# A round of an image's build put ahead of a contraction on TensorE, and a final norm spread over three engines

**Profile.** One profiled execution on the slowest core, in us unless ns is written; L12 is line 12 of the kernel. 1 busy time (PEld: TensorE's weight loads), 2 busy tenths in 40 slices (PEclk: granted clock), 3 DMA queues, 4 the chain that ended last, 5 costly groups with the idle time before them and its releaser, 6 DMA issues.

```text
span 311.0 us, 6907 instructions
## 1 busy us (share of the span) xinstructions
PE 263.2 (85%) x2773; PEld 149.0 (48%) x2773; DVE 199.6 (64%) x617; ACT 139.3 (45%) x231; POOL 98.7 (32%) x96
## 2 busy tenths in 40 slices
PE   0479999879999889999989769899999899978850
PEld 0137656657867234333424324455555555634640
DVE  0048887965786846776586885236666566875486
ACT  1014111034532840324224226899898989603510
POOL 8727246104342600000010014205551456320055
PEclk9999999999999999999999996999999999999995
DMA  7999800000000000000010000010001000200401
GB/s 210 303 264 232 202 0 2 2 2 2 6 2 1 0 2 0 2 0 0 3 19 0 9 12 1 3 12 12 2 0 19 4 2 3 90 20 25 121 22 39
DMA packets 12307, 12.83 MB, mean 41 GB/s; under 512 B 8378, under 2 KB 10173, under 8 KB 12147
## 3 DMA queue, kind: packets, MB, share of 16 engines
q1 hardware_dynamic: 11040, 9.81, 13.2%
q10 hardware_dynamic: 803, 2.13, 2.1%
q0 software_dynamic: 432, 0.45, 0.9%
HBM read 12.15 MB, written 0.69 MB: 41 GB/s over the span
## 4 chain that ended last, share of the span: by engine, by line
PE 53%; DVE 22%; ACT 9%; issue 7%; DMA 4%; SPq 2%; POOL 1%; ACTq 1%; POOLq 0%; DVEq 0%
PE ps L247 49%; ACT SP_ L561 4%; DMA xP<-in_patches_dram 3%; DVE mx L778 2%; DVE up_sb L956 2%; DVE stat L636 2%; DVE up_sb L961 2%; SPq L296 1%; DVE mx L777 1%; PE ps L1543 1%; ACT SP_ L488 1%; DVE mv L642 1%; SPq L292 1%; DVE yrec L804 1%; ACT more L561 1%
## 5 line engine op out<-in xcount | busy, mean ns | idle before, releaser
L330 POOL TENSOR_TENSOR rstd<-rstd,mhalf 96x4 f32<-96x4 f32 (+1 forms) x17 | 20.3, 1195 | 116.6 <-DVE rstd L647 116.3
L503 ACT ACTIVATE up_sb<-ps 128x384 f32<-128x384 f32 (+1 forms) x44 | 21.5, 491 | 50.3 <-PE ps L247 49.6
L247 PE MATMUL ps<-TA,w 64*128 64x384 f32 (+1 forms) x176 | 39.5, 531 | 4.0 <-DVE up_sb L956 2.0
L381 POOL TENSOR_TENSOR up_sb<-xP 128x1152 f32<-128x1152 f32 x14 | 29.4, 2122 | 38.8 <-DVE mT L1016 28.0
L561 ACT ACTIVATE SP_<-ps 128x1152 f32<-128x1152 f32 x34 | 36.9, 1128 | 5.5 <-PE ps L247 5.5
L247 PE MATMUL ps<-RH,LQ_ 102*128 102x384 bf16 x150 | 32.2, 340 | 3.1 <-ACT SP_ L561 0.9
L247 PE MATMUL ps<-SP_,c 128*32 128x192 f32 x528 | 27.0, 339 | 0.1
L961 DVE TENSOR_TENSOR up_sb<-up_sb,ps 128x384 f32<-128x384 f32 (+1 forms) x33 | 18.3, 554 | 11.9 <-PE ps L247 6.1
L247 PE MATMUL ps<-up_sb,c 128*64 128x192 f32 (+1 forms) x176 | 24.0, 352 | 2.1 <-DVE up_sb L961 2.0
L247 PE MATMUL ps<-idb 128*128 128x512 bf16 x95 | 23.5, 380 | 0.6 <-DMA c<-in_c_dram 0.6
L247 PEld LDWEIGHTS ps<-TA,w 64*128 64x128 f32 (+1 forms) x176 | 13.1, 181 | 18.1 <-issue 6.3
(11 more groups left out here) (253 smaller groups left out, 480.9 us busy)
## 6 DMA issues: line engine op xcount, KB each, us to landing
LQ_<-in_rep_dram SPq DMA_DIRECT2D x8, 576.0 KB, 19.5
SP_<-in_experts_dram SPq DMA_DIRECT2D x12, 97.0 KB, 2.0
w<-in_w_dram ACTq DMA_DIRECT2D x1, 1105.5 KB, 11.9
c<-in_c_dram SPq DMA_DIRECT2D x1, 917.0 KB, 16.4
more<-in_experts_dram SPq DMA_DIRECT2D x1, 812.0 KB, 4.2
xP<-in_patches_dram SPq DMA_DIRECT2D x3, 256.0 KB, 4.3
xP<-in_patches_dram ACTq DMA_DIRECT2D x3, 256.0 KB, 8.1
out_dram<-Y SPq DMA_DIRECT2D x8, 48.0 KB, 1.6
```

Of the source, the lines that this page charges most:

```text
L247: return nc.tensor.matmul(out_, lhsT, rhs, start=start, stop=stop, **k)
L330: nc.gpsimd.tensor_tensor(part, part, mhalf[:, 0:tiles], ALU.pow).then_inc(S["rstd"], 1)
L381: nc.gpsimd.tensor_tensor(pool_sums[k].rearrange("p j (s n) -> p j s n", s=2), kb[:, b * N:(b + 1) * N].unsqueeze(1).unsqueeze(1).to_broad ...
L503: nc.scalar.activation(silu[0:rows, m % 2, :], ps[0:rows, 3 * (m % 2), 0:CW], ACT.Silu).then_inc(S["silu"], 1)
```

**Starting point.**

- median of 3 runs: 314.87 us (313.96 to 316.6)
- the profiled execution's own time: 312.9 us
- its span: 311.0 us
- busy: TensorE matmul / VectorE / ScalarE / GpSimd: 263.2 / 199.6 / 139.3 / 98.7 us
- mean granted TensorE clock: 0.975 of full speed

**Reference program.**

```python
def _L1_attn_ref(inputs, Wt, Wx, bh, Wa, ba):
    q = jnp.einsum('bld,du->blu', inputs, Wt)
    k = jnp.einsum('bld,ud->blu', inputs, Wx)
    beta = jnp.tanh(q[:, :, None, :] + k[:, None, :, :] + bh)      # 32 units
    alpha = jnp.einsum('bqku,u->bqk', beta, Wa[:, 0]) + ba[0]
    a = jax.nn.softmax(alpha, axis=-1)
    return jnp.einsum('bqk,bkd->bqd', a, inputs)

def _L1_ffn_ref(x, Wr, br, W1, b1, W2, b2, gamma, beta):
    ...                       # two experts chosen for each image, weights w_dense
    h = jax.nn.gelu(jnp.einsum('nd,edf->enf', xf, W1) + b1[:, None, :], approximate=False)
    y = jnp.einsum('enf,efd->end', h, W2) + b2[:, None, :]
    out = jnp.einsum('ne,end->nd', w_dense, y).reshape(B, S, D)
    return _layer_norm(out + x, gamma, beta)

h = h + _L1_attn_ref(_layernorm(h), ...)
h = h + _L1_ffn_ref(_layernorm(h), ...)
```

**Patch.** In `image(b)` the call `build(b, 2)` now stands ahead of `contract(b - 1, RND - 2)`. In the expert layer, `scale_experts(2)` and `scale_experts(3)` move from ahead of the first pair's norm to behind the statistics of pairs 0 and 1. For pairs 0 to 2 the mean is subtracted on VectorE in one instruction, the multiplication by the inverse root goes to ScalarE (four Copy instructions with a scale), gamma and the final sum to GpSimd. GpSimd takes the roots of pairs 0 and 1 ahead of the first final sum. The last pair goes image by image: its two products have a bank and a semaphore step each, and so have its statistics, roots, final sums and stores.

```diff
--- before.py
+++ after.py
@@ -108,7 +108,7 @@
 
             "z4", "fT_mm", "fT", "msum", "rl_mm", "rl_max", "rl_exp", "ld_mm", "r2max", "r2exp", "p_less", "e2exp",
             "wd", "z5", "hb", "dg", "idx", "wk_mm", "wbc", "wdT_mm", "b2w", "b2_mm", "zb", "take_mm", "w1s", "w2s", "e1_mm", "gelu",
-            "o_mm", "y_mean", "y_unit", "y_out", "y_last")}
+            "o_mm", "y_mean", "y_norm", "y_unit", "y_out", "y_last")}
 
 
         w64 = sb("w64", [128, NW64])
@@ -294,15 +294,16 @@
                     skip_runtime_bounds_check_because="a column's number of the NE compared")
                 for k in range(2):
                     sp.dma_start(PICK[:, b - 2, k, :], experts_d[:, bass.ds(pick[k] * ET, ET)]).then_inc(S[f"ld_pair{b // 2}"], 16)
-            for g in range(PAIRS):
-                if g < PAIRS - 1:
-                    sp.wait_ge(S["y_out"], g + 1)
-                else:
-                    sp.wait_ge(S["y_last"], 1)
+            for g in range(PAIRS - 1):
+                sp.wait_ge(S["y_out"], g + 1)
                 for i in range(2):
                     sp.dma_start(out[2 * g:2 * g + 2, i * P:(i + 1) * P, :].rearrange("b p d -> p b d"),
                                  Y[:, 4 * g + i:4 * g + 4:2, :]).then_inc(S["st_out"], 16)
-            sp.wait_ge(S["st_out"], 32 * PAIRS)
+            for i in range(2):
+                sp.wait_ge(S["y_last"], i + 1)
+                sp.dma_start(out[B - 2 + i].rearrange("(t p) d -> p t d", t=2), Y[:, NT - 4 + 2 * i:NT - 2 + 2 * i, :]
+                             ).then_inc(S["st_out"], 16)
+            sp.wait_ge(S["st_out"], 32 * (PAIRS - 1) + 32)
 
 
         @block.gpsimd
@@ -399,16 +400,22 @@
 
             def last_sum(g):
                 t = slice(4 * g, 4 * g + 4)
-                pool.wait_ge(S["y_mean"], g + 1)
-                pool.wait_ge(S["rstd"], ROOT["y"] + g + 1)
-                nc.gpsimd.tensor_tensor(Y[:, t, :], Y[:, t, :], bc(rstd[:, t], D), ALU.mult).then_inc(S["y_unit"], 1)
+                pool.wait_ge(S["y_norm"], g + 1)
+                nc.gpsimd.tensor_tensor(Y[:, t, :], Y[:, t, :], c("gamma")[0:P].unsqueeze(1).to_broadcast([P, 4, D]), ALU.mult
+                                        ).then_inc(S["y_unit"], 1)
                 pool.wait_ge(S["y_unit"], g + 1)
                 nc.gpsimd.tensor_tensor(Y[:, t, :], Y[:, t, :], H[:, t, :], ALU.add).then_inc(S["y_out"], 1)
 
-            for g in range(PAIRS - 1):
-                inv_root("y", g, rstd)
-                last_sum(g)
-            inv_root("y", PAIRS - 1, rstd)
+            inv_root("y", 0, rstd)
+            inv_root("y", 1, rstd)
+            last_sum(0)
+            inv_root("y", 2, rstd)
+            last_sum(1)
+            for i in range(2):
+                pool.wait_ge(S["var"], ROOT["y"] + PAIRS + i)
+                part = rstd[:, NT - 4 + 2 * i:NT - 2 + 2 * i]
+                nc.gpsimd.tensor_tensor(part, part, mhalf[:, 0:2], ALU.pow).then_inc(S["rstd"], 1)
+            last_sum(2)
 
 
         @block.scalar
@@ -607,6 +614,12 @@
 
             for g in range(PAIRS):
                 gelus(g)
+            for g in range(PAIRS - 1):
+                act.wait_ge(S["y_mean"], g + 1)
+                act.wait_ge(S["rstd"], ROOT["y"] + g + 1)
+                for t in range(4 * g, 4 * g + 4):
+                    last = nc.scalar.activation(Y[:, t, :], Y[:, t, :], ACT.Copy, scale=rstd[:, t:t + 1])
+                last.then_inc(S["y_norm"], 1)
 
 
         @block.vector
@@ -1134,8 +1147,7 @@
             dve.wait_ge(S["b2_mm"], 1)
             z4 = Z[:, :, :].rearrange("p (b t) d -> p b t d", t=2)
             V_.tensor_tensor(z4, z4, bank(6, P, B, D).unsqueeze(2).to_broadcast([P, B, 2, D]), ALU.add).then_inc(S["zb"], 1)
-            for g in range(1, PAIRS):
-                scale_experts(g)
+            scale_experts(1)
             dve.wait_ge(S["zb"], 1)
             dve.wait_ge(S["z5"], PAIRS)
 
@@ -1144,22 +1156,41 @@
                 V_.tensor_tensor(Y[:, 4 * g:4 * g + 4, :], Z[:, 4 * g:4 * g + 4, :], bank(6 + g % 2, P, 4, D), ALU.add
                                  ).then_inc(S["fo"], 1)
 
-            for g in range(PAIRS):
+            for g in range(PAIRS - 1):
                 with_residual(g)
                 dve.wait_ge(S["fo"], g + 1)
                 seen(stats(Y, g))
                 seen(moments(g))
                 variance(g)
-                for t in range(4 * g, 4 * g + 4):
-                    last = V_.scalar_tensor_tensor(Y[:, t, :], Y[:, t, :], mv[:, t, 0:1], c("gamma")[0:P],
+                if g < 2:
+                    scale_experts(g + 2)
+                t = slice(4 * g, 4 * g + 4)
+                V_.tensor_tensor(Y[:, t, :], Y[:, t, :], bc(mv[:, t, 0], D), ALU.subtract).then_inc(S["y_mean"], 1)
+
+            for i in range(2):
+                tiles = range(NT - 4 + 2 * i, NT - 2 + 2 * i)
+                t = slice(tiles[0], tiles[1] + 1)
+                dve.wait_ge(S["o_mm"], PAIRS + i)
+                V_.tensor_tensor(Y[:, t, :], Z[:, t, :], bank((7, 4)[i], P, 2, D), ALU.add).then_inc(S["fo"], 1)
+                dve.wait_ge(S["fo"], PAIRS + i)
+                for a in tiles:
+                    last = V_.bn_stats(stat[:, a, :], Y[:, a, :])
+                seen(marked(last))
+                for a in tiles:
+                    last = V_.bn_aggr(mv[:, a, :], stat[:, a, :])
+                seen(marked(last))
+                V_.tensor_scalar(rstd[:, t], mv[:, t, 1], 1e-5, None, ALU.add).then_inc(S["var"], 1)
+            dve.wait_ge(S["hb"], 2)
+            for i in range(2):
+                tiles = range(NT - 4 + 2 * i, NT - 2 + 2 * i)
+                for a in tiles:
+                    last = V_.scalar_tensor_tensor(Y[:, a, :], Y[:, a, :], mv[:, a, 0:1], c("gamma")[0:P],
                                                    ALU.subtract, ALU.mult)
-                last.then_inc(S["y_mean"], 1)
-            dve.wait_ge(S["hb"], 2)
-            dve.wait_ge(S["y_mean"], PAIRS)
-            dve.wait_ge(S["rstd"], ROOT["y"] + PAIRS)
-            for t in range(NT - 4, NT):
-                last = V_.scalar_tensor_tensor(Y[:, t, :], Y[:, t, :], rstd[:, t:t + 1], H[:, t, :], ALU.mult, ALU.add)
-            last.then_inc(S["y_last"], 1)
+                seen(marked(last))
+                dve.wait_ge(S["rstd"], ROOT["y"] + PAIRS + i)
+                for a in tiles:
+                    last = V_.scalar_tensor_tensor(Y[:, a, :], Y[:, a, :], rstd[:, a:a + 1], H[:, a, :], ALU.mult, ALU.add)
+                last.then_inc(S["y_last"], 1)
 
 
         @block.tensor
@@ -1563,9 +1594,9 @@
 
             def image(b):
 
+                build(b, 2)
                 if b:
                     contract(b - 1, RND - 2)
-                build(b, 2)
                 build(b, 3)
                 if b > 1:
                     values(b - 2)
@@ -1645,14 +1676,15 @@
                 pe.wait_ge(S["w2s"], g + 1)
                 pe.wait_ge(S["zb"], 1)
                 after(pe, "fo", g - 1)
-                dst = bank(6 + g % 2, P, 2, 2, D)
                 for i in range(2):
+                    dst = bank(4, P, 2, D) if (g, i) == (PAIRS - 1, 1) else bank(6 + g % 2, P, 2, 2, D)[:, i]
                     pe.wait_ge(S["gelu"], 4 * g + 2 * i + 2)
                     for t in range(2):
                         for k in range(2):
-                            last = mm(dst[:, i, t], G1[:, g, k, i, t * P:(t + 1) * P], W2S[:, g, k, i, :],
+                            last = mm(dst[:, t], G1[:, g, k, i, t * P:(t + 1) * P], W2S[:, g, k, i, :],
                                       start=(k == 0), stop=(k == 1), skip_group_check=True)
-                last.then_inc(S["o_mm"], 1)
+                    if i == 1 or g == PAIRS - 1:
+                        last.then_inc(S["o_mm"], 1)
 
             pe.wait_ge(S["tanh"], (B - 1) * RND + 6)
             last_transposes(0)
```

**Predicted.** TensorE was taken to bound the tanh stage (9.18 us an image); in the tail, GpSimd and the store queue limit the gain. Sum: 314.9 + 2.0 - 1.2 = 315.7 us; predicted 315.6, range 312.6 to 318.2.

**After the run.** The kernel now needs 1.2% more time.

The changed kernel takes 319.19 us (median of 4 runs, 316.18 to 322.3) against 314.41 us; the ratio is 1.0122 with a 95% interval of 1.0074 to 1.0169, so it is slower by about 3.8 us. The ratio leaves out executions in a slower state of the chip (here that of 322.3 us), which the medians count; hence 3.8 us and not their difference of 4.8. The profiled execution took 316.18 us with a span of 314.4 us (before: 312.9 and 311.0 us).

A forecast was written before the change was run, and what follows sets the result against it.

The forecast's parts named there:

- 2.0 us lost by moving the build: Tanh stage: TensorE's waits carried from image to image lose 1 to 3 us by its end, likeliest 2.0.
- 1.2 us gained by the norm: Tail: first two pairs' statistics fill VectorE's 3.18 us wait; the end comes about 1.2 us earlier, not 2.8.
- TensorE's own work set the cycle in the old order: Tanh stage: TensorE has the longer cycle, 9.18 us, against about 8.9 us on ScalarE; reordering removes no TensorE work.
- TensorE had no gap there at all: Tanh stage before the change: TensorE has no gap between the builds of round 2 of images 6 and 7.
- build(b, 2) would wait 0.4 to 0.9 us for the tanh of round 0: Tanh stage: TensorE idles 0.4 to 0.9 us in most images, where the 1.1 us contraction used to fill the time.
- by about as much: Tanh stage: round 2's tanh comes earlier; round 3's build, row maxima and exp come later by about as much.
- strongest way to slower: Waits of build(b, 2) add up to 3.5 us or more over seven images, the tail returns nothing: 318.5 us.
- third pair's sum: Tail: longer path through ScalarE and GpSimd, 1.0 us root per last-pair half ahead; ends near 306.8, before 306.43.
- queue of stores: End of the kernel: four stores queue behind the third pair's sum.
- the last pair's: Tail: the last pair's final sum, which ended at 308.55, should now end near 305.8.

**Why the prediction was wrong: the swap costs twice what was forecast.**

The measured median of 319.19 us lay above the range of 312.6 to 318.2 us: 3.8 us (1.2%) more than before by the ratio, where the sum of the forecast, 2.0 us lost by moving the build and 1.2 us gained by the norm, has 0.8. (The sum gives 315.7 us; the forecast given is 315.6.) The term that was mis-sized is the first: 4.26 us instead of 2.0.

**The main cause.** The slower time comes from moving build(b, 2), the build of round 2 of an image, ahead of contract(b - 1, 6), the last contraction of the image before, on TensorE (the swap). It made the tanh stage, which is the additive attention of the second layer, 4.26 us longer (70.83 to 75.09 us), in the whole change and by itself alike; alone it made the kernel slower by 0.91% (0.52 to 1.30), and by about 4 us between runs of like clock. The new order ties the engines into one loop. The chain that ended last shows it, for image 6, in the changed kernel (start us, us, what):

```profile
253.60 1.77 PE ps L247 x27
...
255.40 0.58 DVE ps L1009
...
256.00 0.23 DVE ast L1010
...
256.26 0.87 DVE mT L1012 x2
257.13 0.14 issue
257.26 1.79 PE ps L247 x27
259.08 0.02 ACT more L568
...
261.16 2.18 ACT SP_ L568 x2
263.34 0.05 issue
263.39 1.82 PE ps L247 x27
```

Build of round 2 and the contraction (1.85 us), row maxima on VectorE (1.86), the first contraction of the image whose build it was, and the build of round 5 (1.82), four tanhs on ScalarE, of rounds 5, 6 and 7 and of round 0 of the next image (4.3), and again the build of round 2: 9.84 us. In the old order the chain from the contraction at 249.59 us to the one an image later, at 258.77 us, takes 9.18 us, of which 8.0 us are TensorE's and 1.14 us one tanh.

**Step by step.**

- That TensorE's own work set the cycle in the old order, and that its order removes none of it: right. With the tanhs of rounds 6 and 7 cut to half in the old order, the stage changed by 0.09 us of 70.83 us, and ScalarE only stood idle longer. That TensorE had no gap there at all was not quite so: in the trace before, build(b, 4) starts 0.89 us behind the values where 0.65 us is enough after the change, and what it waits for is the tanh of round 2.
- That build(b, 2) would wait 0.4 to 0.9 us for the tanh of round 0 where the contraction used to fill the time: right. The waits are 0.47 to 0.94 us in six of seven images, 3.9 us together. With the tanhs of rounds 6 and 7 cut to half in the new order, all but one of the waits went, and the swap's cost fell from 4.26 to 0.47 us.
- That the row maxima come later "by about as much" as round 2's tanh comes earlier was seen, but no wait of TensorE for them was counted. This is the step that failed. The contraction of rounds 0 and 1, contract(b, 0), writes the bank that the subtraction of the maxima has to free, and it waits 0.20 us in each of six images and 0.53 us in image 1. With the build moved alone and one instruction of 0.25 us taken out of VectorE's chain to the maxima, the stage was 2.0 us shorter (75.09 to 73.09 us). What is left, 2.26 us over the old order, is near the forecast 2.0. Since tanhs and maxima lie in one loop, their shares do not add up: either one, shortened, takes away its part.
- The prediction's own strongest way to slower was that the waits of build(b, 2) add up to 3.5 us or more and the tail returns nothing, 318.5 us. It came near what happened, with 3.9 us of such waits; but it too left the maxima out, and the range ended below it, at 318.2 us.
- That the norm's change moves the end forward by 1.2 us, bounded by the third pair's sum and the queue of stores: right in the one trace of the change, where the clock stayed full while TensorE worked there: 1.4 us (from the choice of experts to the end 26.5 us before, 25.1 us after). The third pair's sum ended at 310.92 us and the last pair's at 311.20 us; without the 4.8 us by which all of this part starts later that is 306.1 and 306.4 us, where 306.8 and 305.8 were forecast. The last stores were issued from 311.80 us on, behind the third pair's two, which is the queue that was forecast.
- What the forecast lacked there: the stretch depends on the granted clock. With the norm's change alone the kernel was the same (0.9989 and 1.0016), and both of its traces had the clock at 1.2 GHz from 292 us on. Then the same stretch took 29.3 and 29.4 us. The old norm took 27.5 us with the tanhs halved in the old order, where the clock fell near 292.8 us, and 28.0 us with the build moved and the chain to the maxima shortened, where it fell near 292.4 us: 1.0 and 1.5 us more than its 26.5. In these two traces VectorE still waited 3.02 and 3.04 us for the experts' load ahead of the norm, so the slow matmuls up to there cost it little. The new norm starts as soon as TensorE delivers, and then waits for TensorE. That it gains at full clock rests on the one trace of the whole change; no timed run of the norm's change alone shows it (312.7 us at its lowest, and 312.6 us for the kernel before).

So the sum is +4.3 us for the swap and between -1.4 and about 0 us for the norm, 2.9 to 4.3 us together. With the measured 3.8 us that agrees within the interval (2.3 to 5.3 us). What stays open is why the clock falls at that place in one execution and not in another of the same kernel, and whether the change makes it more frequent.

**What to carry to other kernels.**

When an engine is full but not waiting, as TensorE was here, moving a call ahead on it removes none of its work, and can add waits. First write down the whole loop in both orders, with every wait that the moved call has, and every wait of those that it displaces or delays, down to the small ones: 0.20 us an image made 1.2 us of the 2.3 us by which the forecast was too low here. Work that stands on an engine's queue ahead of a call that must wait is worth having there: here a contraction of 1.1 us hid the wait for the tanh, and without it TensorE stood still 0.5 to 0.9 us in six images. And a tail that is rearranged so that VectorE follows TensorE without slack depends on TensorE's clock, so price it at both levels: the new one here took 25.1 us with TensorE at work at 2.4 GHz, and 29.3 us where the clock fell to 1.2 GHz.

**What was not expected of the hardware.**

- In the first trace of the norm's change alone the granted clock fell to half in the last part while TensorE was busy in most of each microsecond (1.00 in 290 to 291, 0.43 in 291 to 292), and was still at half at 304 us although TensorE was then busy 1.00 of each. Another trace, with the whole change, had the same busy times there (1.00 and 0.43 in 295 to 297) and kept the full clock.
- The power of -0.5 on GpSimd took 1.38 us for two instructions of 96x2, 0.69 us each, where one of 96x4 takes 1.0 to 1.1 us; the forecast had 1.0 us for each half.

```profile
308.14 1.38 POOL L417 TENSOR_TENSOR rstd<-rstd,mhalf 96x2 f32<-96x2 f32 x2
```
